# Second layer norm's deviation from a running sum and ScalarE's squares, in an attention and mixture-of-experts kernel

### What is the reference?

```python
x = x + attention(_layernorm(x), ctx)          # scores, softmax, values: 8 x 112 x 375
x_flat = _layernorm(x).reshape(-1, 256)
router_probs = softmax(x_flat @ gate_w); expert_idx = argmax(router_probs)
for e in range(8):
    h = gelu(x_flat @ w1[e] + b1[e], approximate=False)     # 256 -> 1024
    y = h @ w2[e] + b2[e]                                   # 1024 -> 256
    out = out + where(expert_idx == e, expert_w, 0)[:, None] * y
x = x + out

def _layernorm(x, eps=1e-05):
    m = mean(x); v = var(x)
    return (x - m) / sqrt(v + eps)
```

### What was edited?

The mean of the second layer norm now comes from the sum that the residual's instruction accumulates, times 1/D. ScalarE centres the row, then squares it with a running sum; a 257th column of constant sqrt(eps D) adds eps to the variance. GpSimd's power reads that sum. Around it, the order of work changes: x of batch 0 is loaded from ScalarE's queue and the gate weights from SyncE's; in the head the context is transposed before x; the gate's mean is one product and an addition; the rank of a batch is issued inside the next batch's value product; for the last two batches ScalarE converts the positions; GpSimd's order at the end differs; and TensorE has fillers (transposes of the identity that nobody reads) before the last rank and before the experts.

```diff
             def centre2(b):
                 sc.wait_ge(x1_ready, b + 1)
                 sc.wait_ge(x2_mv, b + 1)
-                sc.activation(x2c[:, b, :], tok[:, b, 0:D], ACT.Identity, bias=tok[:, b, MEAN:MEAN + 1], scale=-1.0
+                sc.activation(x2c[:, b, 0:D], tok[:, b, 0:D], ACT.Identity, bias=tok[:, b, MEAN:MEAN + 1], scale=-1.0
                               ).then_inc(x2_ready, 1)
+                sc.wait_ge(x2_ready, b + 1)
+                sc.wait_ge(eps_set, 1)
+                sc.activation(squares[:], x2c[:, b, :], ACT.Square, scale=D ** -0.5,
+                              accum_out=tok[:, b, RSTD:RSTD + 1]).then_inc(x2_var, 1)
...
                 if b >= 1:
                     centre2(b - 1)
+                if 1 <= b < B - 1:
                     weigh(b - 1)
...
+            position(B - 2)
             centre2(B - 1)
+            weigh(B - 2)
             weigh(B - 1)
+            position(B - 1)
...
-                                         in1=x_sb[:, b, :], op0=ALU.mult, op1=ALU.add).then_inc(x1_ready, 1)
-
-            def deviation(b):
+                                         in1=x_sb[:, b, :], op0=ALU.mult, op1=ALU.add, accum_out=x1_sum[:, b:b + 1]
+                                         ).then_inc(x1_ready, 1)
+
+            def middle(b):
 
                 dve.wait_ge(x1_ready, b + 1)
-                dve.bn_stats(stat2[:], tok[:, b, 0:D]).then_inc(x2_stat, 1)
-                dve.wait_ge(x2_stat, b + 1)
-                dve.bn_aggr(tok[:, b, MEAN:RSTD + 1], stat2[:]).then_inc(x2_mv, 1)
-                dve.wait_ge(x2_mv, b + 1)
-                if b >= 1:
-                    dve.wait_ge(x2_rstd, b)
-                dve.tensor_scalar(var2[:], tok[:, b, RSTD:RSTD + 1], EPS, None, ALU.add).then_inc(x2_var, 1)
+                dve.tensor_scalar(tok[:, b, MEAN:MEAN + 1], x1_sum[:, b:b + 1], 1.0 / D, None, ALU.mult).then_inc(x2_mv, 1)
...
-                pool.tensor_tensor(tok[:, b, RSTD:RSTD + 1], var2[:], power[:, 0:1], ALU.pow).then_inc(x2_rstd, 1)
+                pool.tensor_tensor(tok[:, b, RSTD:RSTD + 1], tok[:, b, RSTD:RSTD + 1], power[:, 0:1], ALU.pow
+                                   ).then_inc(x2_rstd, 1)
...
-            for b in range(B):
-                if b + 1 < B:
-                    count(b)
+            for b in range(B - 2):
+                count(b)
                 inverse_std2(b)
                 if b >= 1:
                     store(b - 1)
                 if b + 6 < B:
                     inverse_std1(b + 6, b + 7)
+
+            store(B - 3)
+            count(B - 2)
+            inverse_std2(B - 2)
+            inverse_std2(B - 1)
+            store(B - 2)
             store(B - 1)
...
             turn_probs(B - 2)
             first_tile(1)
             value(B - 2)
-            rank(B - 3)
             turn_probs(B - 1)
             first_tile(2)
             value(B - 1)
-            rank(B - 2)
-            for b in range(3, B - 3):
+            for b in range(3, B - 2):
                 first_tile(b)
+            keep_busy(8, bank[1])
             rank(B - 1)
...
-            for b in range(B - 3, B):
+            for b in range(B - 2, B):
                 first_tile(b)
+            keep_busy(2, bank[1])
...
-            keep_busy(3)
-
+            keep_busy(2)
+
+            turn_ctx(0)
             turn_xn(0)
-            turn_ctx(0)
...
             residual(B - 1)
-            deviation(B - 1)
-            place(B - 2)
-            first_slots(B - 3)
+            middle(B - 1)
             choose(B - 1)
```

More of the change, by code:

```diff
@@ L1 @@
+import math
 from contextlib import ExitStack
@@ L63, in xattn_moe @@
         gate_sb = sb("gate_sb", [P, DC, NE])
+        gate_part = sb("gate_part", [P, NE])
+        gate_mid = sb("gate_mid", [P, NE])
         bias_rows = sb("bias_rows", [NE * (FC + DC), P])
@@ L98, in xattn_moe @@
         tok = sb("tok", [L, B, ROW])
-        stat2 = sb("stat2", [L, 6])
-        var2 = sb("var2", [L, 1])
         x_logit = sb("x_logit", [L, 3, NE])
         logit = sb("logit", [L, NE])
-        x2c = sb("x2c", [L, B, D])
+        x2c = sb("x2c", [L, B, D + 1])
+        squares = sb("squares", [L, D + 1])
+        x1_sum = sb("x1_sum", [L, B])
         top = sb("top", [L, NE])
@@ L159, in xattn_moe @@
         route_bank = pair[1][:, COLS:2 * COLS]
-        gate_mean_ps = route_bank[:, 0:NE]
+        gate_mean_ps = route_bank[:, 0:DC * NE]
         usual_rank_ps, last_rank_ps = route_bank[0:L, 2 * NE:3 * NE], bank[0][0:L, 0:NE]
@@ L185, in xattn_moe @@
         w2_loaded = [sem(f"w2_loaded{s}") for s in range(SLOTS)]
-        probs_clear, ident_ready, ident_zero, before_one, pool_consts, mean_of_ready, power_set = (
-            sem(n) for n in ("probs_clear", "ident_ready", "ident_zero", "before_one", "pool_consts", "mean_of_ready", "power_set"))
+        probs_clear, ident_ready, ident_zero, before_one, pool_consts, mean_of_ready, power_set, eps_set = (
+            sem(n) for n in ("probs_clear", "ident_ready", "ident_zero", "before_one", "pool_consts", "mean_of_ready", "power_set", "eps_set"))
         CONSTS = 13
         (xn_stat, xn_mv, xn_var, xn_rstd, xn_ready, ctx_turned, xn_turned, xnT_ready, ctxT_ready, scored, max_ready,
-         exp_ready, probs_turned, probsT_ready, valued, rec_ready, x1_ready, x2_stat, x2_mv,
+         exp_ready, probs_turned, probsT_ready, valued, rec_ready, x1_ready, x2_mv,
          x2_var, x2_rstd, x2_ready) = (
@@ L194, in xattn_moe @@
                              "xnT_ready", "ctxT_ready", "scored", "max_ready", "exp_ready", "probs_turned",
-                             "probsT_ready", "valued", "rec_ready", "x1_ready", "x2_stat",
+                             "probsT_ready", "valued", "rec_ready", "x1_ready",
                              "x2_mv", "x2_var", "x2_rstd", "x2_ready"))
@@ L199, in xattn_moe @@
             sem(n) for n in ("std_ready", "gate_rows_ready", "ctx_gate_ready", "x_logit_ready", "logit_ready"))
-        (gate_mean, gate_ready, top_ready, top_found, chosen_ready, shifted_ready, lsum_ready, so_far_ready,
+        (gate_mean, gate_step, gate_ready, top_ready, top_found, chosen_ready, shifted_ready, lsum_ready, so_far_ready,
          ranked, ranked_here, pos_ready, pos_i_ready, hot_ready, row_stored, filled_ready, flags_ready,
          bias_turned, biasT_ready) = (
-            sem(n) for n in ("gate_mean", "gate_ready", "top_ready", "top_found", "chosen_ready",
+            sem(n) for n in ("gate_mean", "gate_step", "gate_ready", "top_ready", "top_found", "chosen_ready",
                              "shifted_ready", "lsum_ready", "so_far_ready", "ranked", "ranked_here", "pos_ready",
@@ L257, in load_batch @@
             def load_batch(b):
-                sp.dma_start(x_sb[:, b, :], x[b]).then_inc(x_loaded[b], 16)
+                if b >= 1:
+                    sp.dma_start(x_sb[:, b, :], x[b]).then_inc(x_loaded[b], 16)
                 if b >= FIRSTS_ON_ACT:
@@ L262, in load_batch @@
                 sp.dma_start(ctx_sb[:, b, 0:2, 0:D], pairs[:, b]).then_inc(ctx_loaded[b], 16)
+                if b == 0:
+                    sp.dma_start(gate_sb[:], gate_w.rearrange("(c p) e -> p c e", p=P)).then_inc(gate_loaded, 16)
             for b in range(B - 2):
@@ L350, in store @@
             def store(b):
-                pool.wait_ge(pos_ready, b + 1)
-                pool.tensor_copy(pos_i[:, b:b + 1], pos[:, b:b + 1]).then_inc(pos_i_ready, 1)
+                if b < B - 2:
+                    pool.wait_ge(pos_ready, b + 1)
+                    pool.tensor_copy(pos_i[:, b:b + 1], pos[:, b:b + 1]).then_inc(pos_i_ready, 1)
                 if b == 0:
@@ L536, in value @@
                                      start=(t == 0), stop=(t == SPLIT - 1))
+                    if t == 0 and b >= 1:
+                        rank(b - 1)
                 last.then_inc(valued, 1)
@@ L558, in first_tile, with keep_busy @@
                               start=(b == 0), stop=(b == B - 1)).then_inc(first_turned[c], 1)
-            def keep_busy(n):
+            def keep_busy(n, room=bank[2]):
                 for _ in range(n):
-                    pe.transpose(bank[2][:, 0:P], ident[:], ident[:])
+                    pe.transpose(room[:, 0:P], ident[:], ident[:])
             pe.wait_ge(ident_ready, 1)
@@ L568, in _ @@
                 pe.transpose(room, ident[:], ident[:])
-            keep_busy(2)
+            keep_busy(3)
             pe.wait_ge(gate_loaded, 16)
             pe.wait_ge(mean_of_ready, 1)
-            for c in range(DC):
-                last = pe.matmul(gate_mean_ps, mean_of[:], gate_sb[:, c, :], start=(c == 0), stop=(c == DC - 1))
-            last.then_inc(gate_mean, 1)
-            keep_busy(3)
+            pe.matmul(gate_mean_ps, mean_of[:], gate_sb[:].rearrange("p c e -> p (c e)"), start=True, stop=True
+                      ).then_inc(gate_mean, 1)
+            keep_busy(2)
+            turn_ctx(0)
             turn_xn(0)
-            turn_ctx(0)
             keep_busy(4)
```

(36 more changed lines are left out.)

### What did one profiled run look like?

How to read it: one execution, slowest core, us unless ns; L and a number is a source line. 1 busy time by engine, 2 the same in 40 slices (tenths; PEclk the granted TensorE clock), 3 DMA queues, 4 the chain that set the end, 5 groups by cost and what they waited for, 6 DMA issues and landing times.

```text
span 115.6 us, 2372 instructions
## 1 busy us (share of the span) xinstructions
PE 106.3 (92%) x696; PEld 93.8 (81%) x696; DVE 52.7 (46%) x238; ACT 56.1 (49%) x185; POOL 34.4 (30%) x78
## 2 busy tenths in 40 slices
PE   4999999999999984999999999999999999999930
PEld 4887577767778663899999989999999899998820
DVE  0565769999888879201584530501402304001130
ACT  0433878879885843435254373708113744209200
POOL 7544530527545666420000030030300300203152
PEclk9999999999999999679999999999999999999999
DMA  2999999999999993115999999999930100100101
GB/s 71 285 313 313 344 278 284 363 372 388 367 397 378 392 346 114 41 40 141 234 311 390 372 394 369 400 362 392 360 103 0 38 16 0 36 0 13 41 27 56
DMA packets 17651, 26.43 MB, mean 229 GB/s; under 512 B 1432, under 2 KB 14853, under 8 KB 17376
## 3 DMA queue, kind: packets, MB, share of 16 engines
q1 hardware_dynamic: 16112, 23.94, 61.4%
q0 software_dynamic: 816, 1.85, 4.6%
q10 hardware_dynamic: 704, 0.40, 1.4%
HBM read 23.14 MB, written 3.31 MB: 229 GB/s over the span
## 4 chain that ended last, share of the span: by engine, by line
PE 74%; DVE 11%; issue 7%; POOL 4%; ACT 1%; POOLq 0%; DVEq 0%; ACTq 0%
PE pair L643 27%; PE bank L666 10%; PE bank L695 9%; PE pair L695 6%; PE bank L535 4%; PE pair L513 3%; PE bank L513 3%; PE pair L488 2%; PE bank L621 1%; DVE stat L957 1%; PE bank L498 1%; DVE tok L951 1%; DVE stat L916 1%; PE bank L563 1%; DVE xn L928 1%
## 5 line engine op out<-in xcount | busy, mean ns | idle before, releaser
L643 PE MATMUL pair<-xsT,w_sb 128*128 128x128 f32 (+1 forms) x256 | 32.7, 287 | 0.3 <-DVE xsT L1075 0.2
L643 PEld LDWEIGHTS pair<-xsT,w_sb 128*128 128x128 f32 x256 | 32.0, 198 | 0.9 <-issue 0.7
L874 ACT ACTIVATE actT<-pair,biasT 128x144 f32<-128x144 f32 x64 | 19.3, 385 | 25.0 <-PE pair L643 14.3
L419 POOL DMA_INDIRECT out_dram<-res,rows x8 | 7.8, 978 | 53.9 <-DVE res L1115 44.0
L1101 DVE COPY xsT<-bank 128x256 f32<-128x256 f32 x7 | 3.0, 424 | 25.3 <-PE bank L621 25.3
L535 PE MATMUL bank<-ctx_sb,probsT 128*112 128x264 f32 x48 | 12.1, 388 | 0.7 <-ACT ctx_sb L825 0.7
L666 PE MATMUL bank<-actT,w_sb 128*128 128x144 f32 x96 | 12.4, 286 | 0.0
L666 PEld LDWEIGHTS bank<-actT,w_sb 128*128 128x128 f32 x96 | 12.0, 190 | 0.0
L695 PE MATMUL bank<-w_sb,actT 128*128 128x256 f32 x48 | 10.9, 379 | 0.0
L363 POOL DMA_INDIRECT token_table<-tok,pos_i x8 | 8.1, 1018 | 8.2 <-DVE tok L951 5.4
L885 ACT ACTIVATE yT_extra<-bank,biasT 128x16 f32<-128x16 f32 x16 | 4.9, 312 | 10.5 <-PE bank L666 9.4
(11 more groups left out here) (152 smaller groups left out, 159.3 us busy)
## 6 DMA issues: line engine op xcount, KB each, us to landing
w_sb<-in_L_ffn_w_dram SPq DMA_DIRECT2D x16, 1024.0 KB, 11.1
ctx_sb<-in_ctx_dram SPq DMA_DIRECT2D x8, 256.0 KB, 4.7
token_table<-rows SPq DMA_DIRECT2D x1, 1170.0 KB, 8.0
rows<-token_table SPq DMA_DIRECT2D x9, 130.0 KB, 2.8
b_rows<-in_L_ffn_b_dram SPq DMA_DIRECT2D x1, 1024.0 KB, 6.0
x_sb<-in_x_dram SPq DMA_DIRECT2D x8, 112.0 KB, 4.5
ctx_sb<-in_ctx_dram SPq DMA_DIRECT2D x5, 128.0 KB, 4.1
ctx_sb<-in_ctx_dram ACTq DMA_DIRECT2D x3, 128.0 KB, 4.0
```

The costliest lines, as they stand in the source:

```text
L419: pool.indirect_dma_start(out=out_rows, in_=res[:, slot, :], in_offset=None, out_offset=bass.IndirectOffsetOnAxis(ap=rows[:, rows_of, TOKE ...
L643: last = pe.matmul(hid_bank[k][:, at:at + n], w1_sb[:, slot, c, bass.ts(f, P)], xsT[:, j % 2, c, 0:n], start=(c == 0), stop=(c == DC - 1))
L874: last = sc.activation(actT[:, place, f, :], hid_bank[k][:, at:at + TILE], ACT.Gelu, bias=biasT[:, bass.ds(e * FC + f, 1)], scale=1.0)
```

### What were the times without the change?

| | before |
|---|---|
| median of three runs | 118.33 us (117.06 to 118.85) |
| profiled execution, its own time | 117.43 us |
| its span, first to last instruction | 115.6 us |
| TensorE busy | 106.3 us, 92% |
| VectorE busy | 52.7 us, 46% |
| ScalarE busy | 56.1 us, 49% |
| GpSimd busy | 34.4 us, 30% |
| GpSimd's power for the second deviation (L340) | x8, mean 561 ns |
| VectorE's second statistics (L957, L959, L963) | x8, means 415, 182 and 154 ns |
| granted TensorE clock, 47.4 to 53.2 us | 0.73; 1.00 in the stretches on either side |

### Faster or slower?

The edit cost 3.6% of the run time.

The changed kernel takes 122.01 us (median of four runs, 120.91 to 122.35), the kernel before 117.85 us (median of four runs, 117.06 to 118.85): a ratio of 1.036, 95% interval 1.025 to 1.047, slower. The profiled execution took 121.81 us, its span is 120.1 us against 115.6 us.

The account below looks back on a forecast made before the run. The prediction took TensorE and ScalarE alike to hold the batch loop, about 3.9 us per batch. Its terms, 4.0 + 1.4 - 0.6 - 0.9 - 2.0 = +1.9 us, gave 120.2 us, range 117.2 to 122.8 us.

Parts of the forecast that it names:

- a clock that still falls: Around the first expert layer: case in which the granted clock drops despite the fillers; time about 122 us.
- The loop: Batch loop: squares in series before the Exp add about 4.0 us over four full iterations, 1.4 us over the last two.
- The head: Before the batch loop: context transposed before x should start the first scores about 0.6 us sooner than 8.20.
- The end of the loop: Last batches: position, placing and counting move ahead, no batch statistics before the last choice; gain about 0.9 us.
- The clock: First expert layer: fillers close the 1.7 us gap before the last rank; 3.57 us instead of 5.62, gain 2.0 us.
- the row compared with: Expert stage: profile entry for later first layers, 3.57 us, which the first expert's layer was forecast to match.

### Why the prediction held in time, and where its sum did not

The forecast was 120.2 us, within 117.2 to 122.8 us; 122.01 us was measured, 4.2 us more than before instead of 1.9 us more. That this lies in the range is partly luck: the loop was forecast 1.9 us too long, which covered part of some 4.1 us missing elsewhere in the sum. The forecast gave about 122 us only for a clock that still falls, and it did not fall; and it gave more chance to a time within 2% (0.47) than to one slower by over 2% (0.43), which is what was measured.

**The main cause.** The batch loop became 3.5 us longer (30.01 us instead of 26.51 us between the first and the last copy of transposed probabilities), because the change put a round trip into ScalarE's program: it squares the centred row, GpSimd raises the sum to the power, and the Exp that needs the result is ScalarE's next instruction. The squares alone, put into the kernel before, make the loop as long (30.00 us). The new order also holds a second wait, on TensorE: a batch's rank stands in the middle of the next batch's value product and waits for VectorE's placing of the batch before. It holds the loop at 30.45 us when VectorE's statistics are put back. The lengths show it:

| squares ahead of the Exp that waits for them | rank inside the value product | loop, us | kernel, us |
|---|---|---|---|
| yes | yes (the change) | 30.01 | 122.01 |
| no, VectorE's statistics put back | yes | 30.45 | 120.38 |
| yes, in the kernel before | no | 30.00 | 120.87 |
| no, VectorE's statistics put back | no | 26.54 | 117.02 |
| squares kept, Exp one iteration later with doubled buffers | no | 25.98 | 117.97 |

The third line has the kernel before around it, the others the changed one. The second line hides what the squares cost, since VectorE's statistics lengthen just the turn that VectorE and TensorE take around the rank. In the change itself that turn, 4.69 us from residual to residual (34.06 to 38.75 us), holds 0.96 us in which VectorE waits for the late Exp; without it about 3.7 us would be left, an estimate from these two numbers, and that is less than the old 3.89 us. So the 3.5 us of the change are the squares' round trip; what the rank inside the value product costs there by itself is not shown, as no run kept it with the squares and an Exp that does not wait.

**The loop: right mechanism, too large.** The prediction named the series of centring, squares, power and Exp and priced it at 1.1 us in each of four full iterations and 1.4 us in the last two together. The trace shows the series as named: the squares took 0.42 us and their accumulator read 0.19 us, GpSimd's power followed, and ScalarE idled 0.72 to 0.75 us where it had idled 0.28 us. The Trainium skill ("Perfetto Trace Analysis", Tensor Engine Instruction) says that ScalarE, VectorE and GpSimd run in strict order; the trace agrees, since the next probability copy, which needed nothing of that Exp and whose input TensorE had finished at 34.26 us, began at 36.20 us, 0.30 us after the Exp. But the full iterations grew by 2.77 us in all instead of 4.0 us (17.74 to 33.71 us before, 17.46 to 36.20 us after), and the last two by 0.73 us. One full iteration (29.82 to 33.71 us before, 31.51 to 36.20 us after) grew by 0.80 us: the Exp began 1.82 us after the centring instead of 0.80 us, close to the 1.1 us forecast, but the next copy followed it by 0.30 us instead of 0.44 us, and the centring came 0.08 us earlier. In the kernel before, one full iteration had already been 4.28 us long; it grew by only 0.38 us. In the first of the last two, the running sum took away a wait of 0.89 us that ScalarE had had for VectorE's mean. The rank inside the value product was not in the sum at all. In the changed kernel TensorE shows only 0.4 us of waiting for it; with VectorE's statistics put back it shows 3.5 us.

**The squares' work itself is free here.** With the Exp moved one iteration later, its buffers doubled and the rank behind the value product, an iteration takes 3.89 us with the squares in it, just as before without them. What they cost in the change is the round trip to GpSimd and back ahead of an instruction that could have waited.

**The head: 0.6 us forecast, 0.28 us seen.** The context was to reach the scores earlier, but the gate weights, now second on SyncE's queue, landed 3.32 us after their issue, and TensorE waited 0.7 us for them. The first scores began at 8.51 instead of 8.20 us and ended at 10.00 instead of 10.29 us. x of batch 0, moved to another queue, gained little: its statistics began at 2.97 us instead of 3.06 us. The Trainium skill ("DMA: Bandwidth & Descriptors", Issuing engines are not separate DMA queues) says that another issuing engine saves only issue time; the trace agrees: this load was issued at 0.81 us from the new queue and at 0.80 us from the old, and gained 0.09 us. The first probability copy stood at 13.63 to 14.47 us in five of the six profiles with the new loads (at 15.01 us in the sixth, of an execution of 118.78 us) and at 13.96 and 14.50 us in the two with the old, so no gain of the head is shown.

**The end of the loop: 0.9 us gain forecast, 0.30 us lost.** From the last probability copy to the first expert layer the changed kernel took 7.39 us, the kernel before 7.09 us. The prediction had positions, placing and counting move ahead, and did not see what GpSimd's order puts behind a store: the power of batch 6 now stands behind the store of batch 5 and began 2.45 us after its input was ready (45.20 to 47.65 us). ScalarE, VectorE and TensorE waited in turn, though of ScalarE's delay only 0.37 us was for the power: the centring and squares of batch 7 stand ahead of that Exp until 47.96 us. That is read from the trace and was not tried by itself. With the squares put into the kernel before, and its old order at the end, the stretch took 6.89 us (44.50 to 51.39 us), so the new order as a whole gave nothing there.

**The clock: 2.0 us forecast, 1.46 us seen.** Before, TensorE had been idle for 1.66 us ahead of the last rank, and the granted clock was 0.50 (1.2 GHz) from 47.5 to 50.0 us; after, it was 1.00 (2.4 GHz) in the first expert layer. The term was mis-sized because the row compared with, 3.57 us, belongs to a layer of 128-column tiles; the first expert's has 144 columns, and such layers take 3.92 us. From first layer to second it went from 5.46 us to 4.00 us. That the fillers did it is not shown: the kernel before with the squares alone has no new filler, and its first layer also took 4.00 us at a clock of 1.00.

**Not in the sum: the second biases, 1.55 us, and late rows, 0.43 us.** The table's last store began 2.1 us later (51.03 instead of 48.91 us), the load of the second biases stands behind the rows' loads on SyncE and was issued 2.51 us later, and it landed 8.1 us after its issue instead of 6.0 us. VectorE adds these biases ahead of the fourth tile, so TensorE stood still although its weights were there. With that load asked for ahead of the wait for the table, the kernel took 120.33 us instead of 122.01 us, and the stop was gone.

### What carries over to other kernels?

Work taken off one engine can cost more than it saves where its new place has a round trip to another engine right ahead of an instruction that needs the result; read the in-order neighbour behind the moved work, and if it waits, issue it an iteration later and double what it reads. When undoing the suspected part gives nothing back, look for a second limit of the same length before dropping the first: here, with the statistics back on VectorE, the loop came down from 30.45 to 26.54 us only when the rank had moved as well. And ask whether undoing a part puts back work that makes the second limit bind. When two durations are compared for a clock or a gain, compare the same tile shape.

### What was not expected of the hardware?

- The granted clock stayed at 1.00 into the expert stage in a kernel without new fillers, where TensorE waited 1.20 and 1.33 us in the loop's last iterations and 0.99 us ahead of the last rank; in the kernel before, with one gap of 1.66 us there, it fell to 0.50. What decides between them stays open.
- The same 1,024 KB load of the second biases, from the same place in the program, landed 6.0 to 8.1 us after its issue in the profiles of kernels that issue it behind the rows. Why it took longest in the changed kernel was not tried.
